# A graph layer: counting by bucket in another order, and the transposed h in two buffers

### What does this kernel compute?

```python
def _layernorm(x, axis=-1, eps=1e-05):
    m = jnp.mean(x, axis=axis, keepdims=True)
    v = jnp.var(x, axis=axis, keepdims=True)
    return (x - m) / jnp.sqrt(v + eps)
...
    def _L0_gnn_ref(node_features, edge_index, edge_features, mW1, mb1, mW2, mb2, uW1, ub1, uW2, ub2):
...
        i_idx = edge_index[0]
        j_idx = edge_index[1]
        node_i = node_features[i_idx]
        node_j = node_features[j_idx]
        msg_input = jnp.concatenate([node_i, node_j, edge_features], axis=-1)
        h = jax.nn.relu(msg_input @ mW1 + mb1)
        messages = h @ mW2 + mb2
        aggregated = jax.ops.segment_sum(messages, i_idx, num_segments=node_features.shape[0])
        update_input = jnp.concatenate([node_features, aggregated], axis=-1)
        u = jax.nn.relu(update_input @ uW1 + ub1)
        updated = u @ uW2 + ub2
        return node_features + updated
    edge_index = jnp.stack([src, dst])
    h = jnp.maximum(_layernorm(x, axis=-1), 0.0)
    x = x + _L0_gnn_ref(h, edge_index, edge_attr_16, ...)
    return x
```

### What was edited?

The edge buckets are compared in float16, one bucket per instruction, and the number of edges of every cell (a bucket in a group of columns) comes from a reduction over these comparisons instead of from a running count. TensorE now sums the cells before its first tile. The offsets are added into the first column of each cell before the running count, so that the running count yields the position; the positions are then masked by one product and summed over the buckets by a tree of additions. The statistics have eight rows in place of four: `slot(t)` makes the scale of tile t + 2 and the statistics of tile t + 4, and ScalarE normalises tile t + 2 in `node_part(t)`. hT has two buffers (the second in the space of eT); TensorE transposes tile t + 1, and ScalarE copies it, at the start of `node_part(t)`. The calls of `slot` stand at other places between VectorE's work.

```diff
...
         q_f = carve(NP, EC)
+        bucket_h = q_f.bitcast(f16)[:, 0:EC]
         mask = carve(NP, EC * BLK).bitcast(i32).rearrange("p (c r) -> p c r", r=BLK)
...
         eT = sb("eT", [128, 2, 2, 128], bf16)
+        hT_more = eT[:, :, :, :].rearrange("p b u n -> p (b u n)").bitcast(f32).rearrange("p (k n) -> p k n", n=128)
         hid = sb("hid", [128, 2, H])
         carve = carver(hid[:, :, :].rearrange("p b h -> p (b h)"))
-        hT = carve(128, KD * 128).rearrange("p (k n) -> p k n", n=128)
+        hT = [carve(128, KD * 128).rearrange("p (k n) -> p k n", n=128), hT_more[:, :, :]]
         h_t = [carve(NP, D) for _ in range(2)]
...
             "kept1", (("ahead", [128, FRONT * 2 * H], f32), ("run_t", [NP, NT * EC + 1], f16),
-                      ("hot_t", [NP, NT * EC + 1], bf16)),
+                      ("hot_t", [NP, NT * EC + 1], f16)),
             (("A", [NP, NT, 2, H], f32r),),
...
                 act.wait_ge(var_set, t + 1)
-                a.activation(stat[0:NP, t % 4, 8:9], stat[0:NP, t % 4, 7:8], ACT.Sqrt, bias=epsc[0:NP, :]
+                a.activation(stat[0:NP, t % 8, 8:9], stat[0:NP, t % 8, 7:8], ACT.Sqrt, bias=epsc[0:NP, :]
                              ).then_inc(std_set, 1)
...
                 wait(act, xh_set, t - 1)
-                a.activation(h_t[t % 2], x_t[t % XR], ACT.Relu, bias=stat[0:NP, t % 4, 10:11],
-                             scale=stat[0:NP, t % 4, 9:10]).then_inc(h_set, 1)
+                a.activation(h_t[t % 2], x_t[t % XR], ACT.Relu, bias=stat[0:NP, t % 8, 10:11],
+                             scale=stat[0:NP, t % 8, 9:10]).then_inc(h_set, 1)
+
+            def copy_hT(t):
+                act.wait_ge(hT_done, t + 1)
+                wait(act, A_done, t - 1)
+                a.copy(hT[t % 2][:, :, 0:NP], ps[:, 0, 0:KD * 128].rearrange("p (k n) -> p k n", n=128)[:, :, 0:NP]
+                       ).then_inc(hT_set, 1)
 
             def node_part(t):
+                if t + 4 < NT:
+                    std(t + 4)
                 if t + 2 < NT:
-                    std(t + 2)
+                    normalise(t + 2)
                 if t + 1 < NT:
-                    normalise(t + 1)
-                act.wait_ge(hT_done, t + 1)
-                wait(act, A_done, t)
-                a.copy(hT[:, :, 0:NP], ps[:, 0, 0:KD * 128].rearrange("p (k n) -> p k n", n=128)[:, :, 0:NP]
-                       ).then_inc(hT_set, 1)
+                    copy_hT(t + 1)
                 act.wait_ge(B_done, t + 1)
...
             a.copy(q_upd[:, :], ps[:, 6, 0:KH]).then_inc(q_set, 1)
+            std(2)
+            std(3)
             piece1(0)
...
                 act.wait_ge(upd_stored[b], 16 * (KH // 2))
+            normalise(1)
+            copy_hT(0)
             for t in range(FRONT):
...
             def slot(t):
-                if t + 1 < NT:
-                    scales(t + 1)
                 if t + 2 < NT:
-                    statistics(t + 2)
+                    scales(t + 2)
+                if t + 4 < NT:
+                    statistics(t + 4)
 
...
             link(v.scalar_tensor_tensor(local1, bucket, -float(NP), local1, ALU.mult, ALU.add))
-            v.tensor_copy(meta[:, :, 2], local1).then_inc(keys_set, 1)
-
-            def compare(k):
-                rows = slice(AC * k, AC * (k + 1))
-                v.tensor_tensor(hot[:, rows, :], bucket.rearrange("p (o c) -> p o c", o=1).to_broadcast([NP, AC, EC]),
-                                cols0[0:NP, rows].rearrange("p (a o) -> p a o", o=1).to_broadcast([NP, AC, EC]),
-                                ALU.is_equal).then_inc(buckets_set, 1)
-
-            def count(k):
-                part = slice(AC * k * EC, AC * (k + 1) * EC)
-                dve.wait_ge(buckets_set, k + 1)
-                link(v.tensor_tensor_scan(run_t[:, part], hot_t[:, part], hot_t[:, part], 0.0, ALU.add, ALU.max))
-
-            compare(0)
+            link(v.tensor_copy(bucket_h, bucket))
+            v.tensor_copy(meta[:, :, 2], local1)
+
+            for a in range(NT):
+                last = v.tensor_scalar(hot[:, a, :], bucket_h, float(a), None, ALU.is_equal)
+            link(last)
+            cells_ag = blocks[0:NP, :].rearrange("p (a g) -> p a g", g=NG)
+            v.tensor_reduce(cells_ag[:, :, 0:NG - 1], hot[:, :, 0:GC * (NG - 1)].rearrange("p a (g c) -> p a g c", c=GC),
+                            AX.X, ALU.add)
+            link(v.tensor_reduce(cells_ag[:, :, NG - 1:NG],
+                                 hot[:, :, GC * (NG - 1):EC].rearrange("p a (o c) -> p a o c", o=1), AX.X, ALU.add))
+            v.tensor_copy(cells_b, blocks[0:NP, :]).then_inc(cells_set, 1)
             scales(0)
+            statistics(2)
             dve.wait_ge(we_loaded, 32)
...
             v.tensor_tensor(we_b[2], we_f, we_b[1], ALU.subtract).then_inc(we_split, 1)
-            slot(0)
-            compare(1)
-            compare(2)
-            rest1(0)
-            slot(1)
-            compare(3)
-            compare(4)
-            rest1(1)
-            slot(2)
-            count(0)
-            count(1)
-            slot(3)
-            count(2)
-            slot(4)
-            count(3)
-            slot(5)
-            count(4)
-            slot(6)
-
-            dve.wait_ge(upd_done, KH)
-            v.memset(upto[:, :, 0], 0.0)
-            runs = run.rearrange("p (k a) c -> p k a c", k=NA)
-            upto_v = upto[:, :, 1:].rearrange("p k (a g) -> p k a g", g=NG)
-            for k in range(NA):
-                v.tensor_copy(upto_v[:, k, :, 0:NG - 1], runs[:, k, :, GC - 1:GC * (NG - 1):GC])
-            link(v.tensor_copy(upto_v[:, :, :, NG - 1], runs[:, :, :, EC - 1]))
-            v.tensor_tensor(cells_b.rearrange("p (k m) -> p k m", k=NA), upto[:, :, 1:], upto[:, :, 0:AC * NG],
-                            ALU.subtract).then_inc(cells_set, 1)
+            scales(1)
+            statistics(3)
 
...
 
+            slot(0)
+            dve.wait_ge(upd_done, KH)
             starts_ag = starts[:, :, 0:NT].rearrange("p g a -> p a g")
...
                                         ps[0:NP, 6, 256:256 + C1].rearrange("p (a g) -> p a g", g=NG), ALU.mult, ALU.add))
-            link(v.scalar_tensor_tensor(offset.rearrange("p (k m) -> p k m", k=NA),
-                                        offset.rearrange("p (k m) -> p k m", k=NA), -1.0, upto[:, :, 0:AC * NG],
-                                        ALU.add, ALU.subtract))
+            v.memset(upto[:, :, 0], 0.0)
+            link(v.tensor_tensor(upto[:, :, 1:], offset.rearrange("p (k m) -> p k m", k=NA),
+                                 cells_b.rearrange("p (k m) -> p k m", k=NA), ALU.add))
+            link(v.tensor_tensor(offset.rearrange("p (k m) -> p k m", k=NA), offset.rearrange("p (k m) -> p k m", k=NA),
+                                 upto[:, :, 0:AC * NG], ALU.subtract))
+            hot_first = hot[:, :, 0:GC * (NG - 1) + 1:GC]
+            link(v.tensor_tensor(hot_first, hot_first, off_ag, ALU.add))
+            rest1(0)
+            rest1(1)
+            for k in range(NA):
+                part = slice(AC * k * EC, AC * (k + 1) * EC)
+                link(v.tensor_tensor_scan(run_t[:, part], hot_t[:, part], hot_t[:, part], 0.0, ALU.add, ALU.max))
+                slot(k + 1)
+            link(v.tensor_tensor(hot_first, hot_first, off_ag, ALU.subtract))
+            flat = slice(0, NT * EC)
+            link(v.tensor_tensor(run_t[:, flat], run_t[:, flat], hot_t[:, flat], ALU.mult))
+            slot(6)
+            for n in (12, 6, 3):
+                link(v.tensor_tensor(run[:, 0:n, :], run[:, 0:n, :], run[:, n:2 * n, :], ALU.add))
             slot(7)
+            v.tensor_tensor(run[:, 0, :], run[:, 0, :], run[:, 1, :], ALU.add)
+            link(v.tensor_tensor(run[:, 2, :], run[:, 2, :], run[:, NT - 1, :], ALU.add))
+            link(v.tensor_tensor(pos_f, run[:, 0, :], run[:, 2, :], ALU.add))
 
...
 
-            def positions(g0, g1):
-                c0, c1 = g0 * GC, min(g1 * GC, EC)
-                full = min(g1, NG - 1)
-                cf = full * GC
-                part = run[:, :, c0:cf].rearrange("p a (g c) -> p a g c", c=GC)
-                for lo in range(0, NT, NA):
-                    rows = slice(lo, lo + NA)
-                    last = v.tensor_tensor(
-                        part[:, rows], part[:, rows],
-                        off_ag[:, rows, g0:full].rearrange("p a (g o) -> p a g o", o=1).to_broadcast(
-                            [NP, NA, full - g0, GC]), ALU.add)
-                if g1 == NG:
-                    last = v.tensor_tensor(run[:, :, cf:EC], run[:, :, cf:EC],
-                                           off_ag[:, :, NG - 1:NG].to_broadcast([NP, NT, EC - cf]), ALU.add)
-                link(last)
-                c = slice(c0, c1)
-                link(v.tensor_tensor(run[:, :, c], run[:, :, c], hot[:, :, c], ALU.mult))
-                v.tensor_reduce(pos_f[:, c], run[:, :, c].rearrange("p a c -> p c a"), AX.X, ALU.add)
-
```

(46 more changed lines are left out.)

### What did one profiled run look like?

How to read it: one execution, slowest core, us unless ns; L and a number is a source line. 1 busy time by engine, 2 the same in 40 slices (tenths; PEclk the granted TensorE clock), 3 DMA queues, 4 the chain that set the end, 5 groups by cost and what they waited for, 6 DMA issues and landing times.

```text
span 1385.8 us, 30019 instructions
## 1 busy us (share of the span) xinstructions
PE 1242.4 (90%) x6789; PEld 816.6 (59%) x6879; DVE 1143.2 (82%) x2205; ACT 766.5 (55%) x2101; POOL 692.4 (50%) x658
## 2 busy tenths in 40 slices
PE   4776779888888499999999999999999999979998
PEld 2443357667668355555555555555555555459998
DVE  4769997888888399999999999999999999844444
ACT  1323324444444477777777777777777777633332
POOL 1222225666666766666666666666666666500000
PEclk9797889999999799999999999999999999989999
DMA  6764213323322366676666766776666667866400
GB/s 204 253 228 153 80 50 105 111 88 105 103 85 93 102 196 190 195 191 186 197 193 190 193 191 194 191 192 191 191 192 190 194 185 192 168 165 171 126 22 26
DMA packets 122055, 217.29 MB, mean 157 GB/s; under 512 B 20125, under 2 KB 74772, under 8 KB 122010
## 3 DMA queue, kind: packets, MB, share of 16 engines
q0 software_dynamic: 43872, 141.28, 36.0%
q1 hardware_dynamic: 67462, 58.40, 14.8%
q10 hardware_dynamic: 10676, 17.05, 4.0%
HBM read 164.63 MB, written 51.89 MB: 156 GB/s over the span
## 4 chain that ended last, share of the span: by engine, by line
PE 66%; DMA 13%; DVE 10%; issue 5%; ACT 3%; DVEq 2%; POOL 1%; SPq 1%; another core or an unknown queue 0%; ACTq 0%; POOLq 0%
PE ps L1111 12%; PE ps L1121 11%; PE ps L1068 10%; DMA rec<-records 9%; PE ps L1179 7%; PE ps L1113 5%; DVE mid L956 4%; PE ps L1046 4%; PE ps L1124 3%; PE ps L1170 3%; PE ps L1125 3%; PE ps L1052 2%; DMA U_dram<-selb 2%; PE ps L1056 2%; PE ps L1100 2%
## 5 line engine op out<-in xcount | busy, mean ns | idle before, releaser
L485 POOL DMA_INDIRECT mid<-B_dram,rec x480 | 476.6, 993 | 269.0 <-issue 129.3
L1111 PE MATMUL ps<-A,selT 125*128 x960 | 407.4, 505 | 6.0 <-DVE mid L956 3.9
L956 DVE TENSOR_TENSOR mid<-ps,mid 128x512 f32<-128x512 f32 x480 | 322.5, 688 | 26.6 <-issue 10.1
L1111 PEld LDWEIGHTS ps<-A,selT 125*128 125x128 f32 x960 | 175.3, 190 | 167.5 <-issue 155.2
L1121 PE MATMUL ps<-hid,sel 128*125 128x512 f32 x480 | 257.9, 619 | 0.0
L618 ACT ACTIVATE hid<-mid 128x512 f32<-128x512 f32 x240 | 151.8, 633 | 166.0 <-DVE mid L956 166.0
L471 POOL DMA_INDIRECT records<-mid,block_row x114 | 153.5, 1347 | 116.6 <-DVE mid L888 88.2
L895 DVE TENSOR_SCALAR S<-iotaq,S 125x512 bf16<-125x512 f16 (+1 forms) x425 | 150.8, 425 | 35.8 <-PE ps L1068 35.7
L1068 PE MATMUL ps<-tiles,S 125*128 125x208 bf16 x1690 | 156.6, 255 | 13.0 <-DVE tiles L907 7.2
L963 DVE SCALAR_TENSOR_TENSOR hid_lo<-mid,hid_hi 128x512 fp32r<-128x512 f32 x240 | 164.3, 685 | 0.6 <-ACT hid_hi L620 0.4
L948 DVE TENSOR_TENSOR S<-S,ps 125x512 f32 x240 | 162.6, 678 | 1.9 <-PE ps L1125 1.9
(11 more groups left out here) (180 smaller groups left out, 1634.4 us busy)
## 6 DMA issues: line engine op xcount, KB each, us to landing
records<-S SPq DMA_DIRECT2D x10, 1584.0 KB, 13.7
rec<-records SPq DMA_DIRECT2D x240, 66.0 KB
mid<-B_dram,rec POOLq DMA_INDIRECT x480
B_dram<-rec ACTq DMA_DIRECT2D x25, 250.0 KB
U_dram<-selb ACTq DMA_DIRECT2D x25, 250.0 KB
late<-U_dram SPq DMA_DIRECT2D x25, 250.0 KB
mid<-in_edge_attr_dram SPq DMA_DIRECT2D x28, 117.2 KB
late<-xh_dram SPq DMA_DIRECT2D x25, 125.0 KB
```

The costliest lines, as they stand in the source:

```text
L485: nc.gpsimd.indirect_dma_start(g[:, s, u, :], None, B_dram[:, :], bass.IndirectOffsetOnAxis(ap=rec_i[:, s, u, 0:1], axis=0)).then_inc(gath ...
L956: v.tensor_tensor(g[:, s, u, :], z_ps[:, u, :], g[:, s, u, :], ALU.add).then_inc(z_summed, 1)
L1111: mm(z_ps[:, u, :], selT[0:NP, b, u, :], A[:, ds(k, 1), n, :].rearrange("p t h -> p (t h)"), start=n == 0, stop=False)
```

### What were the times without the change?

| what | value |
|---|---|
| time, median of 3 runs | 1387.89 us (1382.67 to 1390.19) |
| the profiled execution: its own time / its span | 1387.84 us / 1385.8 us |
| TensorE busy | 1242.4 us (90%) |
| VectorE busy | 1143.2 us (82%) |
| ScalarE busy | 766.5 us (55%) |
| GpSimd busy | 692.4 us (50%) |
| VectorE busy in the stretch 100 to 150 us | 48.90 of 50 us |
| TensorE / VectorE busy in the stretch 250 to 300 us | 44.65 / 40.01 of 50 us |
| DMA share and rate in the stretch 50 to 100 us | 0.70, 239 GB/s |
| granted clock of TensorE, whole span | 0.956 |

### What happened to the run time?

The kernel now needs 3.2% less time.

The changed kernel takes 1344.84 us (median of 4 runs, 1339.2 to 1349.17), the kernel before 1389.04 us beside it: a ratio of 0.968, 95% interval 0.963 to 0.974. The profiled execution, the longest of the four, took 1349.17 us with a span of 1346.2 us; so the spans of the two traces differ by 39.6 us and the medians by 44.2.

A forecast was written before the change was run, and what follows sets the result against it. TensorE was taken to pace the groups, and stores beside the zero fill, then VectorE's scales, to hold the front. 1387.9 - 24 (groups) - 9 (front) = 1355 us, range 1332 to 1378.

The forecast's parts named there:

- 24 us in the groups: 29 groups after the front, eleven carrying a node tile: transposing one tile ahead saves 24 us over eleven tiles.
- 9 us in the front: Opening stage of 14 node tiles before the groups: ends near 170 us instead of 180.9, counted as minus 9 us.
- up to 2.7 to 4.3 us a tile: Node tiles between groups: TensorE's wait for transposed h and most slow products after it vanish, saving this much per tile.
- takes back: Groups: VectorE, busy about 84% of the stage, cancels some of TensorE's saving, leaving 2.2 us for each of eleven tiles.
- start some 16 us later: Front: counting precedes the first scale and the first normalise precedes the weight product, so tiles start near 53 us.
- the last six tiles at 7 us each: Front: after eight tiles at 10 us by the stores, six take 7 us, so it ends near 175 us.
- a few us more from VectorE's work moving up: Front: drift of VectorE's work brings the end from near 175 us to near 170.
- the way to slower: Counting reduction at 2.08 ns an element, 22 us; front ends 27 us later, groups return only 12: 1403 us; slower 0.08.

### Why was the prediction right, and where its terms were off?

The main cause of the outcome is hT made one tile ahead in a second buffer. With that part alone, which includes normalising a tile earlier, the kernel took 1345.7 us beside 1391.98 us for the kernel before; the whole change took 1344.84 us beside 1389.04 us. With the new counting alone it took 1393.64 us beside 1391.98 us.

The forecast was 1355 us, from 24 us in the groups and 9 us in the front. The direction and the mechanism in the groups were right; both terms were mis-sized, in opposite directions. The groups gained 40.5 us and the front 1.7 us, so the errors of 16.5 and 7.3 us partly cancelled, which was luck.

The groups. The forecast read TensorE as the limit there, waiting 2.67 us per tile for hT and then running some products slowly, and put the saving at up to 2.7 to 4.3 us a tile; that held: 9.93 to 5.88 us, 4.05 us on average over the tiles. What was mis-sized was the next step, in which VectorE, about 84% busy over the stage, takes back so much that 2.2 us a tile remain. The groups shortened by 40.5 us, 3.7 us for each of eleven tiles. VectorE was 84% busy because it waited for TensorE, and it went close to 100% here: its own work stayed at 17.1 us a round, and the round went from 21.2 to 17.3 us. Over the stage its work was 225 us before and 222 us after. So VectorE's work alone would have let the stage of 270 us shrink by some 45 us, where the forecast took 24. VectorE's wait for TensorE's group products, 35.7 us before, fell to 0.1 us of idle time at that instruction.

The two parts of that saving can be told apart in the traces. The wait was 28.6 us in total over the eleven tiles. The products with the message weights right behind it took 32.8 us before and 20.7 us after, and the next set of products 23.7 and 21.4 us: 14.4 us of slow products. Together that is 43 us of the about 44.6 us by which the eleven tiles became shorter. The stage gained some 4 us less than the tiles, and TensorE's idle time ahead of group products grew by as much, from 13.0 to 17.2 us.

The clock in these rows: the same four products took 1.98 us in three of the eleven tiles and more, 2.45 to 3.64 us, in the eight others, behind waits of 2.0 to 2.7 us that TensorE spent idle in every tile. A slow set and a fast set of the kernel before, with the granted clock third from the end:

```profile
348.20:351.70 3.50, 3.50 (x5) 1.52 (x6) 3.50 (x8) 0.00 (x0) 2.68 (x4) 0.53 0.26 79
369.40:371.20 1.80, 1.80 (x5) 0.84 (x6) 1.80 (x2) 0.00 (x0) 1.78 (x3) 1.00 0.23 81
```

The slow set ran at 0.53 of 2.4 GHz, near the lower level of 1.2 GHz, and the fast one at 1.00. Over a round the clock was 0.92, and without the wait it was 1.00. The Trainium skill, "TensorE: Matmul & The Clock Gate" (Part 1: The HAM clock gate), says that the engine's resting state is the half rate of 1.2 GHz and that activity lifts it to 2.4 GHz. The trace agrees: the slow products took up to 1.84 times as long (3.64 against 1.98 us), and they vanished with the idle time before them.

The front. Forecast: start some 16 us later, end 9 us earlier. Measured: 13.0 us later and 1.7 us earlier, so about 7 of the 9 us did not come. The late start was read rightly, from the program's order: the counting stands ahead of the first scale on VectorE, and ScalarE's normalise that needs this scale stands ahead of the copies that TensorE's weight product waits for. Moving the first scales ahead of the counting gave 1330.62 us and a front that ends 17.9 us earlier than with the whole change. Beside the 1345.7 us of the old counting with the same hT, the shorter counting is then worth 15 us. With the late start it was worth nothing that can be measured: 1344.84 us. The old counting with its first scales earlier was not run; there VectorE was busy 96.4 of the 100 us from 100 to 200 us, and the first group product waited 15.4 us for it.

What was mis-sized was the end of the front, where the forecast had the last six tiles at 7 us each and a few us more from VectorE's work moving up: measured were 55 us for these six, 9.2 us each. Three of them ran in 6 us each, but tiles 8 and 9, counted from 0, took 11 us and more, with waits for the copy that itself waits for the store of B, and TensorE then waited 6.5 us for the hT of tile 13: ScalarE, ahead of copying it, waited for the statistics of tile 16, and VectorE made these only behind its block rows. With these statistics, and the scale of tile 14, put ahead of the block rows that wait vanished, yet the first group product came only 3 us earlier, and the time, 1344.48 us, did not move beyond its spread.

The counting's reduction was sized well: 11.1 us for 10,500 elements, 1.06 ns each, where the forecast took 1.25 ns or less and named 2.08 ns, the rate of the old reduction across buckets, as the way to slower. That 2.08 was itself misread, from a mean over two shapes: apart, the old reduction took 4.95 us for 2,250 elements and 3.62 us for 1,625, which is 2.2 ns each. It moves only the way to slower, by about 1 us. The Trainium skill, "VectorE: DVE Perf Modes" (The perf-mode tier table), says that a reduction has only the slowest mode and that an operation on two tensors in bfloat16 runs at up to twice that rate; here they are float16. The trace agrees on the second step: the masking product took 6.17 us for 10,625 elements, 0.58 ns each. Why the old reduction took twice as long an element as the new one stays open: it ran over elements 850 bytes apart (425 columns of 2 bytes) and added 25 for each result, the new one over neighbours and 15, and no run here separates these differences.

### What carries over to other kernels?

When an engine runs behind another in a loop, its busy share says little about what it will take back: set its own work per round (17.1 us here) against the round of the pacing engine without its wait (two groups in 10.7 us and a tile in 5.9 us, so 16.6 us). The larger of the two was close to what came: 17.2 to 17.3 us. A wait on the pacing engine cost itself and the slow products behind it here, so that making hT a tile ahead, which removes 28.6 us of waiting, took 43 us out of the tiles and 40.5 us out of the stage. And before shortening work on an engine, look at what is put ahead of its first hand-over: 14 us were lost there, and the first two scales and the split of the edge weights moved up brought them back.

### What did the runs show of the hardware that had not been expected?

In the kernel before, TensorE idled 2.0 to 2.7 us in each of the eleven tiles, and its products ran slow behind that in eight of them (granted clock 0.53 in the one read above) and at full speed in three; with the new counting alone, behind the same waits, in six and in five. A VectorE reduction over contiguous 16-bit elements took 1.06 ns an element, one over elements 850 bytes apart 2.2 ns.
